# Moving the per-chunk output step of a mixture-of-experts stage out of the last expert, with its square on ScalarE

## The chip, the cores and the metric

One Trainium2 chip, 8 cores. Each core runs the same program on one of the 8 sequences of the batch (4096 tokens of 1024 features); nothing is exchanged between the cores. The time is that of the slowest core, in microseconds of the device.

## The reference

Two layers in a row, each between two layer norms and with a residual. The first is a causal linear attention; the second, where the change lies, is a dense mixture of 8 experts:

```
x = x + _layernorm(attn(_layernorm(x)))                  # kept as x1
t = _layernorm(x)                                        # kept as t
logits = silu(t @ rw1 + rb1) @ rw2 + rb2
w  = softmax over the two largest logits, 0 elsewhere
eh = silu(einsum('td,edh->teh', t, ew1) + eb1)           # 8 experts, 1024 -> 2048
eo = einsum('teh,ehd->ted', eh, ew2) + eb2               # 2048 -> 1024
y  = t + einsum('te,ted->td', w, eo)
out = x + _layernorm(y)
```

Every expert is computed for every token. All sizes are fixed, and the weights are rounded to bfloat16 on their way into SBUF.

## The kernel before

The program has three blocks, one behind the other: A (attention, chunks of 128 tokens), B (router) and C (experts). A leaves x1 in the DRAM tensor x1s (float32) and t in ts (bfloat16), and t also transposed in SBUF as tT. The norm statistics of block A (`emit_ln_stats`, lines 322 to 350) take a sum on VectorE and, beside it, a Square with an accumulated sum on ScalarE (line 328); four times a chunk.

Block C works in 2 groups of 16 chunks (2048 tokens). Its accumulator yac holds one group in SBUF as bfloat16. Per group:

- Start values: for each chunk two small matmuls (line 945) put w @ eb2 into the PSUM tile peo0, and ScalarE copies it to yac (line 961). One tile serves all, so each pair of matmuls waits for the copy before it. The copy of chunk ci also waits for `slot_guard[ci]`, the read of yac's old value.
- 8 experts, each over four blocks of 512 tokens. A block is 128 matmuls of the up projection (line 982) into peh0 and peh1, with 16 SiLU evictions to ehb on ScalarE (line 993), then for each of its 4 chunks 32 matmuls of the down projection (line 1019) into peo0 or peo1 and one VectorE instruction that adds the weighted result to yac (line 1032).
- The weights of the next expert are loaded by GpSimd's queue (lines 844 and 850) once the last use of the tile is over. Group 1 runs the experts in reverse and begins with the expert that group 0 ended on, so nothing is loaded between the groups.

In the last expert of each group the output step of each chunk, `emit_pc`, is emitted in between: behind the accumulation of chunk ci comes the output step of chunk ci - 1, and then `emit_pc_dma` for chunk ci. The step adds t (tc, line 913), takes the statistics (`emit_ln3`: the sum on VectorE, line 865, the square as a VectorE product into the PSUM tile pcsq, line 867, its sum, line 869, four operations on single columns, the Sqrt on ScalarE, line 884, and the reciprocal, line 887), normalizes (line 921), adds x1 in place (line 925) and stores (line 928). `emit_pc_dma` loads x1c (line 900, two buffers by parity) and tc (line 904, one buffer, free once line 913 has read it). The step of chunk 15 follows the expert.

Every engine's instructions, and those DMAs that the sync engine (SP) issues, run in the order in which they are emitted; `Sched.emit` turns dependences on other engines and on DMAs into semaphore waits ahead of an instruction. Line 120 is the place where these waits stand.

Of the kernel before, what the change touches and what calls it, by code (L numbers as in the profile page):

```python
# [8 lines left out]
F32 = mybir.dt.float32  # L9
BF16 = mybir.dt.bfloat16  # L10
I32 = mybir.dt.int32
AF = mybir.ActivationFunctionType
ALU = mybir.AluOpType
AX = mybir.AxisListType

NB, NTOK, E = 8, 4096, 1024
H, D = 16, 64
C = 128
# [141 lines left out]
def build(debug=False, n_chunks=NCH, phases="ABC", stage=999,  # L160
# [33 lines left out]
    with ExitStack() as octx:  # L194
# [618 lines left out]
        with ExitStack() as cctx:  # L813
# [4 lines left out]
            yac = ce(nc.sbuf_tensor("yac", [128, CPG, E], BF16))  # L818
            eb1_sb = ce(nc.sbuf_tensor("eb1_sb", [128, NEXP, KT2], F32))
            eb2_bf = ce(nc.sbuf_tensor("eb2_bf", [NEXP, E], BF16))  # L820
            x1c = ce(nc.sbuf_tensor("x1c", [128, 2, E], F32))
            tc = ce(nc.sbuf_tensor("tc", [128, E], BF16))
            yf = ce(nc.sbuf_tensor("yf", [128, E], F32))
            ylnb = ce(nc.sbuf_tensor("ylnb", [128, E], BF16))
# [2 lines left out]
            peh1 = ce(nc.psum_tensor("peh1", [128, 512], F32))  # L827
            peo0 = ce(nc.psum_tensor("peo0", [128, 1024], F32))
            peo1 = ce(nc.psum_tensor("peo1", [128, 1024], F32))
            pcsq = ce(nc.psum_tensor("pcsq", [128, 1024], F32))  # L830

            s3 = Sched(nc, cctx, "c")
            s3.self_chain = self_chain
# [25 lines left out]
            ew2_lastuse = None  # L859
            t_out_final = []  # L860

            def emit_ln3(src_ap, after_tok, off=0, guards=()):
                c_sx, c_sq, c_m, c_a, c_msq, c_b, c_s, c_rs = (
                    off + i for i in range(8))
                t_sx = s3.emit(V, lambda e: e.reduce_sum(  # L865
                    sc3[:, c_sx:c_sx + 1], src_ap, axis=AX.X), after=after_tok)
                t_mul = s3.emit(V, lambda e: e.tensor_tensor(  # L867
                    pcsq[:, :], src_ap, src_ap, ALU.mult), after=after_tok)
                t_ssq = s3.emit(V, lambda e: e.reduce_sum(  # L869
                    sc3[:, c_sq:c_sq + 1], pcsq[:, :], axis=AX.X),  # L870
                    after=[t_mul])
                t_m = s3.emit(V, lambda e: e.tensor_scalar(
                    sc3[:, c_m:c_m + 1], sc3[:, c_sx:c_sx + 1], 1.0 / E, None,
                    ALU.mult), after=[t_sx])
                t_a = s3.emit(V, lambda e: e.tensor_scalar(
                    sc3[:, c_a:c_a + 1], sc3[:, c_sq:c_sq + 1], 1.0 / E, EPS,
                    ALU.mult, ALU.add), after=[t_ssq])
                t_msq = s3.emit(V, lambda e: e.tensor_tensor(
                    sc3[:, c_msq:c_msq + 1], sc3[:, c_m:c_m + 1],
                    sc3[:, c_m:c_m + 1], ALU.mult), after=[t_m])  # L880
                t_b = s3.emit(V, lambda e: e.tensor_tensor(
                    sc3[:, c_b:c_b + 1], sc3[:, c_a:c_a + 1],
                    sc3[:, c_msq:c_msq + 1], ALU.subtract), after=[t_a, t_msq])
                t_s = s3.emit(S, lambda e: e.activation(  # L884
                    sc3[:, c_s:c_s + 1], sc3[:, c_b:c_b + 1], AF.Sqrt),
                    after=[t_b] + list(guards))
                t_rs = s3.emit(V, lambda e: e.reciprocal(
                    sc3[:, c_rs:c_rs + 1], sc3[:, c_s:c_s + 1]), after=[t_s])
                return ([t_rs], sc3[:, c_rs:c_rs + 1], sc3[:, c_m:c_m + 1])

            slot_guard = [None] * CPG
            peo_guard = [None, None]
            pcdma = {}
            pc = {"x1_rd": [None, None], "x1_od": [None, None],
                  "tc_rd": None, "ob_last": None}

            def emit_pc_dma(cg):
                par = cg % 2
                aftx = [t for t in (pc["x1_rd"][par], pc["x1_od"][par]) if t]
                t_x1c = s3.emit(SY, lambda e, cg=cg, par=par: e.dma_start(  # L900
                    x1c[:, par, :], x1s[cg * C:(cg + 1) * C, :]),
                    after=aftx, dma=f"dpcx{par}")
                aftt = [pc["tc_rd"]] if pc["tc_rd"] else []
                t_tc = s3.emit(SY, lambda e, cg=cg: e.dma_start(
                    tc[:, :], ts_[cg * C:(cg + 1) * C, :]),
                    after=aftt, dma="dpct")
                pcdma[cg] = (t_x1c, t_tc)

            def emit_pc(g, ci, t_yacc_tok):
                cg = g * CPG + ci  # L910
                par = cg % 2
                t_x1c, t_tc = pcdma[cg]
                t_y = s3.emit(V, lambda e, ci=ci: e.tensor_tensor(  # L913
                    yf[:, :], yac[:, ci, :], tc[:, :], ALU.add),
                    after=[t_tc, t_yacc_tok])
                slot_guard[ci] = t_y
                guards = [pc["ob_last"]] if pc["ob_last"] else []
                ln_toks, rs_ap, m_ap = emit_ln3(
                    yf[:, :], [t_y], off=8 * par, guards=guards)
                t_yln = s3.emit(V, lambda e, rs_ap=rs_ap, m_ap=m_ap:  # L920
                                e.tensor_scalar(ylnb[:, :],  # L921
                                                yf[:, :], m_ap, rs_ap,
                                                ALU.subtract, ALU.mult),
                                after=ln_toks)
                t_ob = s3.emit(V, lambda e, par=par: e.tensor_tensor(  # L925
                    x1c[:, par, :], ylnb[:, :], x1c[:, par, :], ALU.add),
                    after=[t_yln, t_x1c])
                t_od = s3.emit(SY, lambda e, cg=cg, par=par: e.dma_start(
                    out[cg * C:(cg + 1) * C, :], x1c[:, par, :]),
                    after=[t_ob], dma=f"dout{par}")  # L930
                pc["x1_rd"][par] = t_ob
                pc["x1_od"][par] = t_od
                pc["tc_rd"] = t_y
                pc["ob_last"] = t_ob

            for g in range(NGRP):
                tok0 = g * TPG
                ch0 = g * CPG
# [29 lines left out]
                elist = list(range(NEXP)) if g == 0 else list(range(NEXP - 1, -1, -1))  # L968
                for ei, eidx in enumerate(elist):
                    first = (g == 0 and ei == 0)  # L970
                    is_last = (ei == NEXP - 1)
                    if not (g == 1 and ei == 0):
                        t_ew2 = load_ew2(eidx, [ew2_lastuse] if ew2_lastuse else [])
                    for t4 in range(TPG // 512):
# [37 lines left out]
                        for sub in range(4):  # L1012
                            ci = t4 * 4 + sub
                            po = (peo0, peo1)[sub % 2]
                            t_mm = None
                            for nh in range(2):
                                for k in range(KT2):
                                    def f(e, sub=sub, nh=nh, k=k, po=po):
                                        return e.matmul(  # L1019
                                            po[:, nh * 512:(nh + 1) * 512],  # L1020
                                            ehb[:, k, sub * 128:(sub + 1) * 128],
                                            ew2_bf[:, k, nh * 512:(nh + 1) * 512],
                                            start=(k == 0), stop=(k == KT2 - 1))
                                    aft = []
                                    if nh == 0 and k == 0:
                                        aft = [t_ehev[KT2 - 1], t_ew2]
                                        if peo_free[sub % 2] is not None:
                                            aft.append(peo_free[sub % 2])
                                    t_mm = s3.emit(T, f, after=aft)
                            ew2_lastuse = t_mm  # L1030
                            def facc(e, ci=ci, po=po, eidx=eidx, ch0=ch0):
                                return e.scalar_tensor_tensor(  # L1032
                                    yac[:, ci, :], po[:, :],
                                    wsb[:, ch0 + ci, eidx:eidx + 1],
                                    yac[:, ci, :], ALU.mult, ALU.add)
                            t_yacc_last[ci] = s3.emit(V, facc,
                                                      after=[t_mm, t_yacc_last[ci]])
                            peo_free[sub % 2] = t_yacc_last[ci]
                            if is_last:
                                if ci >= 1:  # L1040
                                    emit_pc(g, ci - 1, t_yacc_last[ci - 1])
                                emit_pc_dma(g * CPG + ci)
                    if debug and g == 0 and ei == 0 and t4 == TPG // 512 - 1:
                        t_dbgyac = s3.emit(SY, lambda e: e.dma_start(
                            dbg_yac[:, :, :], yac[:, :, :]),
# [1 line left out]
                            dma="ddbg")  # L1047
                        for i in range(CPG):
                            t_yacc_last[i] = t_dbgyac
                emit_pc(g, CPG - 1, t_yacc_last[CPG - 1])  # L1050
                peo_guard = list(peo_free)

            with nc.Block() as blockC:
                s3.flush(blockC, final_tokens=[
                    ("dout0", s3.cnt["dout0"]), ("dout1", s3.cnt["dout1"])] + (
                    [("ddbg", s3.cnt.get("ddbg", 0))] if debug else []))

    return nc
# [42 lines left out]
```

How the kernel before makes its waits and increments, by code:

```python
            def body(eng):  # L112
                waited = {}
                dense = 0
                for waits, fn, semname, inc in recs[ename]:
                    for sname, v in waits:
                        mv = map_tok(sname, v)
                        if waited.get(sname, 0) >= mv:
                            continue
                        eng.wait_ge(sems[sname], mv)
                        waited[sname] = mv
                    inst = fn(eng)
                    if semname == ename:
                        dense += 1
                        if dense in inc_set:
                            inst.then_inc(sems[semname], 1)
                    else:
                        inst.then_inc(sems[semname], inc)
                for sname, v in extra_final:
                    mv = map_tok(sname, v)
                    if waited.get(sname, 0) >= mv:
                        continue
                    eng.wait_ge(sems[sname], mv)
                    waited[sname] = mv
```

## Time and profile before

| | us |
|---|---|
| median of 3 runs | 7074.85 |
| lowest and highest run | 7003.95 and 7723.2 |
| the profiled execution, its own time | 7010.63 |
| its span, slowest core (core 0) | 7009.1 |
| spans of the other cores | 6987.1 to 7002.5 |
| TensorE busy | 4944.0 (71%) |
| VectorE busy | 1373.7 (20%) |
| ScalarE busy | 1354.5 (19%) |
| mean granted TensorE clock, core 0 | 0.816 |

Everything below is core 0 of the profiled execution, with times in us from the start of its span. Block C begins near 3000. The share of an engine's busy time is over all three blocks; what a part of the change is worth has to be read from the stretch in which it lies, by who waits for whom there. The granted clock is the share of TensorE's full 2.4 GHz: 0.50 is 1.2 GHz. The idle time in front of a group of instructions is put down to whatever released the instruction.

### The profile page before, as it was taken

Reading aid. Unit: us, or ns where it says so; the run is one execution under the profiler, and the core shown is the slowest. Engines: PE = TensorE matmul, PEld = TensorE weight load, DVE = VectorE, ACT = ScalarE, POOL = GpSimd, SP = SyncE. Lnnn points to the kernel's source line nnn. Section 1 sums busy time; section 2 is a strip of 40 time slices with the busy share of each in tenths; the row PEclk is TensorE's granted clock in tenths of the full one; section 3 lists DMA queues with packets and bytes.
Section 4 is the critical chain, followed back from the end, with each engine's and each line's share of the span. In section 5 each row is a group of like instructions: output and inputs, shape, how many; then the busy total and the mean of one; then the engine's idle time right before and its main releaser. Section 6 shows DMA issues by size and latency. Waiting matters only on the chain.

```text
span 7009.1 us, 62232 instructions; the slowest of 8 cores (6987.1 to 7009.1 us)
## 1 busy us (share of the span) xinstructions
PE 4944.0 (71%) x23024; PEld 2252.0 (32%) x23024; DVE 1373.7 (20%) x2636; ACT 1354.5 (19%) x1973; POOL 508.8 (7%) x427
## 2 busy tenths in 40 slices
PE   4444444444444445569999999986599999999965
PEld 1222222222222222224444444432244444444422
DVE  1222222222222221210000000023200000000034
ACT  1222211111211222221111112211211111222211
POOL 1111221111111110000000000000000000000000
PEclk6666666666666666679999999998799999999987
DMA  3010000000000001033113320231102221122211
GB/s 62 25 28 21 21 21 22 21 21 21 22 21 29 24 21 22 1 53 49 23 27 49 49 36 13 49 66 58 45 9 41 48 49 25 25 49 49 45 57 63
DMA packets 92121, 241.45 MB, mean 34 GB/s; under 512 B 7528, under 2 KB 7784, under 8 KB 91824
## 3 DMA queue, kind: packets, MB, share of 16 engines
q0 software_dynamic: 53952, 136.61, 12.0%
q1 hardware_dynamic: 37872, 100.86, 4.4%
q8 instruction: 189, 3.10, 0.2%
q14 instruction: 108, 0.88, 0.0%
HBM read 332.12 MB, written 41.94 MB: 53 GB/s over the span
## 4 chain that ended last, share of the span: by engine, by line
PE 45%; DMA 6%; DVE 4%; ACT 1%; issue 1%; SPq 0%; DVEq 0%; ACTq 0%; POOLq 0%
PE peo L1019 23%; PE peh L982 21%; DMA ew_bf<-ew 4%; DMA tc<-ts 2%; ACT ehb L993 1%; DVE pcsq L867 1%; DVE yf L913 1%; DVE sc L869 1%; DVE sc L865 1%; PE peo L945 0%; DVE x1c L925 0%; ACT yac L961 0%; DVE ylnb L921 0%; DVE yac L1032 0%; ACT L884 0%
## 5 line engine op out<-in xcount | busy, mean ns | idle before, releaser
L982 PE MATMUL peh<-tT,ew_bf 128*128 128x512 bf16 x8192 | 1796.3, 381 | 179.5 <-ACT ehb L993 175.3
L1019 PE MATMUL peo<-ew_bf,ehb 128*128 128x512 bf16 x8192 | 1780.2, 379 | 77.5 <-ACT ehb L993 57.1
L993 ACT ACTIVATE ehb<-peh,eb_sb 128x512 bf16<-128x512 f32 x1024 | 704.2, 688 | 2697.9 <-PE peh L982 2696.7
L982 PEld LDWEIGHTS peh<-tT,ew_bf 128*128 128x128 bf16 x8192 | 804.2, 98 | 1163.2 <-issue 210.4
L1019 PEld LDWEIGHTS peo<-ew_bf,ehb 128*128 128x128 bf16 x8192 | 797.3, 98 | 1060.4 <-issue 111.1
L1032 DVE SCALAR_TENSOR_TENSOR yac<-peo,wsb,yac 128x1024 bf16<-128x1024 f32 x256 | 328.7, 1284 | 3265.7 <-PE peo L1019 3261.9
L542 DVE TENSOR_TENSOR eT<-pm,trium 128x128 bf16<-128x128 f32 x512 | 149.4, 292 | 845.5 <-PE pm L535 845.5
L547 PE MATMUL pbig<-vb,eT 128*128 128x64 bf16 x512 | 108.8, 213 | 280.5 <-DVE eT L542 280.5
L662 PE MATMUL ptr<-identbf,sb_o 128*128 128x128 bf16 x256 | 32.4, 307 | 336.6 <-DVE sb_o L651 336.6
L844 POOL DMA_DIRECT2D ew_bf<-ew x15 | 13.2, 878 | 3206.6 <-PE peh L982 3206.6
L429 PE MATMUL pbig<-Wq_bf,ln1T 128*128 128x512 bf16 x512 | 181.8, 533 | 40.0 <-ACT ln1T L420 40.0
L602 PE MATMUL ptr<-identbf,sb_o 128*128 128x128 bf16 x256 | 32.4, 307 | 248.1 <-DVE sb_o L594 248.1
L519 PE MATMUL ptr<-identbf,kro 128*128 128x128 bf16 x256 | 32.0, 305 | 245.4 <-POOL kro L373 243.5
L612 PE MATMUL pbig<-Wo_bf,qT 128*128 128x512 bf16 x512 | 174.5, 502 | 40.3 <-ACT qT L605 40.3
L345 ACT ACT_TABLE_LOAD x32 | 41.1, 1283 | 813.6 <-DVE scol L341 813.6
L363 POOL TENSOR_TENSOR rt<-qs,sinb 128x512 f32<-128x512 f32 x32 | 40.5, 1265 | 2108.6 <-ACT qs L447 2108.6
L535 PE MATMUL pm<-qT,kTt 64*128 64x128 bf16 x512 | 144.7, 283 | 40.0 <-ACT kTt L522 40.0
L547 PEld LDWEIGHTS pbig<-vb,eT 128*128 128x128 bf16 x512 | 53.5, 104 | 361.2 <-issue 361.2
L415 PE MATMUL ptr<-identbf,ln1b 128*128 128x128 bf16 x256 | 32.4, 306 | 166.8 <-DVE ln1b L408 166.8
L729 PE MATMUL pr<-tT,rw_bf 128*128 128x512 bf16 x512 | 132.1, 426 | 18.2 <-DMA rw_bf<-rw 17.7
L493 DVE CAST vb<-pbig 128x1024 bf16<-128x1024 f32 x32 | 39.2, 1225 | 497.8 <-PE pbig L459 497.8
L662 PEld LDWEIGHTS ptr<-identbf,sb_o 128*128 128x128 bf16 x256 | 24.8, 138 | 345.1 <-issue 345.1
(134 smaller groups left out, 3134.5 us busy)
## 6 DMA issues: line engine op xcount, KB each, us to landing
ew_bf<-ew POOLq DMA_DIRECT2D x30, 4096.0 KB, 28.7
xb<-x SPq DMA_DIRECT2D x32, 512.0 KB, 4.4
x1s<-x1b SPq DMA_DIRECT2D x32, 512.0 KB, 3.1
x1c<-x1s SPq DMA_DIRECT2D x32, 512.0 KB, 4.4
out<-x1c SPq DMA_DIRECT2D x32, 512.0 KB, 3.0
cosb<-cosr SPq DMA_DIRECT2D x32, 256.0 KB, 3.1
sinb<-sinr SPq DMA_DIRECT2D x32, 256.0 KB, 3.5
ts<-sb_o SPq DMA_DIRECT2D x32, 256.0 KB, 2.1
```

What stands on the lines that cost most here:

```text
L429: return e.matmul(pbig0[:, nh * 512:(nh + 1) * 512], ln1T[:, k, :], Wq_bf[:, k, nh * 512:(nh + 1) * 512], start=(k == 0), stop=(k == KT - 1))
L535: e.matmul(pe_slot[:, 128:256], kTt[po:po + 64, tile, :], qT[po:po + 64, tile, :], start=True, stop=True),
L542: e.tensor_tensor(eT[:, slot, 0:128], pe_slot[:, 128:256], trium[:, 0:128], ALU.mult),
L547: t_intra_last = s.emit(T, lambda e, h=h, slot=slot: e.matmul(pbig1[:, h * 64:(h + 1) * 64], eT[:, slot, 0:128], vb[:, h * 64:(h + 1) * 64 ...
L612: return e.matmul(pbig0[:, nh * 512:(nh + 1) * 512], qT[:, k, :], Wo_bf[:, k, nh * 512:(nh + 1) * 512], start=(k == 0), stop=False)
L729: return e.matmul(pr[:, :], rw1_bf[:, k, m * 128:(m + 1) * 128], tT[:, k, t8 * 512:(t8 + 1) * 512], start=(k == 0), stop=(k == KT - 1))
L865: t_sx = s3.emit(V, lambda e: e.reduce_sum(sc3[:, c_sx:c_sx + 1], src_ap, axis=AX.X), after=after_tok)
L867: t_mul = s3.emit(V, lambda e: e.tensor_tensor(pcsq[:, :], src_ap, src_ap, ALU.mult), after=after_tok)
L982: return e.matmul(ph[:, :], ew1_bf[:, k, m * 128:(m + 1) * 128], tT[:, k, tstart:tstart + 512], start=(k == 0), stop=(k == KT - 1))
L993: e.activation(ehb[:, m, :], ph[:, :], AF.Silu, bias=eb1_sb[:, eidx, m:m + 1]),
L1019: return e.matmul(po[:, nh * 512:(nh + 1) * 512], ehb[:, k, sub * 128:(sub + 1) * 128], ew2_bf[:, k, nh * 512:(nh + 1) * 512], start=(k == ...
L1032: return e.scalar_tensor_tensor(yac[:, ci, :], po[:, :], wsb[:, ch0 + ci, eidx:eidx + 1], yac[:, ci, :], ALU.mult, ALU.add)
```

## The change

The output step leaves the last expert. A loop over the 16 chunks of the group follows the eight experts. In it both loads of a chunk, x1c and tc, wait for the adder of the chunk before (`t_prev_out`) and for the landing of its store (`t_prev_od`); x1c has one buffer instead of two. The square is taken on ScalarE, as an activation with an accumulated sum that writes its elements into tc, and pcsq is gone. The guards that held the Sqrt behind the last adder are gone too; the statistics use the same 8 columns for each chunk. Debug branches are left out here.

```diff
-            x1c = ce(nc.sbuf_tensor("x1c", [128, 2, E], F32))
+            x1c = ce(nc.sbuf_tensor("x1c", [128, E], F32))
-            pcsq = ce(nc.psum_tensor("pcsq", [128, 1024], F32))
...
-                t_mul = s3.emit(V, lambda e: e.tensor_tensor(
-                    pcsq[:, :], src_ap, src_ap, ALU.mult), after=after_tok)
-                t_ssq = s3.emit(V, lambda e: e.reduce_sum(
-                    sc3[:, c_sq:c_sq + 1], pcsq[:, :], axis=AX.X),
-                    after=[t_mul])
+                t_sq = s3.emit(S, lambda e: e.activation(
+                    tc[:, :], src_ap, AF.Square,
+                    accum_out=sc3[:, c_sq:c_sq + 1]), after=after_tok)
...
-                    after=[t_b] + list(guards))
+                    after=[t_b])
...
-                            if is_last:
-                                if ci >= 1:
-                                    emit_pc(g, ci - 1, t_yacc_last[ci - 1])
-                                emit_pc_dma(g * CPG + ci)
...
-                emit_pc(g, CPG - 1, t_yacc_last[CPG - 1])
+                for ci in range(CPG):
+                    cg = ch0 + ci
+                    aft_in = ([t_prev_out] if t_prev_out else []) + (
+                        [t_prev_od] if t_prev_od else [])
+                    t_x1c = s3.emit(SY, lambda e, cg=cg: e.dma_start(
+                        x1c[:, :], x1s[cg * C:(cg + 1) * C, :]),
+                        after=aft_in, dma="dpcx")
+                    t_tc = s3.emit(SY, lambda e, cg=cg: e.dma_start(
+                        tc[:, :], ts_[cg * C:(cg + 1) * C, :]),
+                        after=aft_in, dma="dpct")
+                    t_y = s3.emit(V, lambda e, ci=ci: e.tensor_tensor(
+                        yf[:, :], yac[:, ci, :], tc[:, :], ALU.add),
+                        after=[t_tc, t_yacc_last[ci]] + ...)
+                    slot_guard[ci] = t_y
+                    ln_toks, rs_ap, m_ap = emit_ln3(yf[:, :], [t_y])
+                    t_yln = s3.emit(V, ... tensor_scalar(ylnb, yf, m_ap, rs_ap,
+                                    ALU.subtract, ALU.mult), after=ln_toks)
+                    t_ob = s3.emit(V, lambda e: e.tensor_tensor(
+                        x1c[:, :], ylnb[:, :], x1c[:, :], ALU.add),
+                        after=[t_yln, t_x1c])
+                    t_od = s3.emit(SY, lambda e, cg=cg: e.dma_start(
+                        out[cg * C:(cg + 1) * C, :], x1c[:, :]),
+                        after=[t_ob], dma="dout")
+                    t_prev_out = t_ob
+                    t_prev_od = t_od
                 peo_guard = list(peo_free)
```

## Rows read from the trace of the kernel before

**Rows 1.** The page's part 4, the chain that ended last, by line: share of the span.

```profile
PE peo L1019 23%; PE peh L982 21%; DMA ew_bf<-ew 4%; DMA tc<-ts 2%; ACT ehb L993 1%; DVE pcsq L867 1%; DVE yf L913 1%; DVE sc L869 1%; DVE sc L865 1%; PE peo L945 0%; DVE x1c L925 0%; ACT yac L961 0%; DVE ylnb L921 0%; DVE yac L1032 0%; ACT L884 0%
```

**Rows 2.** Busy time by stage: an ordinary expert, group 0's last, group 1's last.

```profile
core 0: us, PE busy (x) PEld busy (x) DVE busy (x) ACT busy (x) POOL busy (x), PEclk, DMA share, GB/s
4416.90:4643.90 227.00, 221.87 (x1025) 99.92 (x1026) 20.54 (x16) 44.02 (x64) 2.02 (x2) 1.00 0.23 38
4643.90:5012.00 368.10, 228.46 (x1026) 100.87 (x1024) 143.49 (x191) 56.24 (x87) 1.14 (x1) 0.82 0.23 65
6635.10:7009.10 374.00, 229.34 (x1025) 101.14 (x1022) 145.58 (x193) 56.25 (x87) 1.14 (x1) 0.81 0.23 66
```

**Rows 3.** Instruction groups of group 0's last expert: busy, mean ns, idle before.

```profile
L982 PE MATMUL peh<-tT,ew_bf 128*128 128x512 bf16 x512 | 116.9, 391 | 87.3 <-ACT ehb L993 87.3
...
L913 DVE TENSOR_TENSOR yf<-yac,tc 128x1024 f32<-128x1024 bf16 x16 | 19.6, 1226 | 51.6 <-DMA tc<-ts 50.9 <-DVE yac L1032 0.7
```

**Rows 4.** Timeline, one chunk of the tail: start us, duration, instruction, [idle before <-releaser].

```profile
4985.44 0.38 SPq L900 DMA_DIRECT2D x1c<-x1s  x1
...
4990.53 1.23 DVE L913 TENSOR_TENSOR yf<-yac,tc 128x1024 f32<-128x1024 bf16 x1 [4.14 <-DMA tc<-ts]
...
4997.47 0.81 DVE L921 TENSOR_SCALAR ylnb<-yf,sc 128x1024 bf16<-128x1024 f32 x1
...
4998.45 1.23 DVE L925 TENSOR_TENSOR x1c<-ylnb,x1c 128x1024 f32<-128x1024 bf16 x1 [0.17 <-DVE ylnb L921]
...
4999.75 0.34 SPq L928 DMA_DIRECT2D out<-x1c  x1
...
5000.18 0.38 SPq L900 DMA_DIRECT2D x1c<-x1s  x1
...
5000.61 0.78 SPq L904 DMA_DIRECT2D tc<-ts  x1
```

**Rows 5.** DMA issues, us to landing: page's part 6, then the last store alone.

```profile
out<-x1c SPq DMA_DIRECT2D x32, 512.0 KB, 3.0
...
sinb<-sinr SPq DMA_DIRECT2D x32, 256.0 KB, 3.5
...
ts<-sb_o SPq DMA_DIRECT2D x32, 256.0 KB, 2.1
...
tc<-ts SPq DMA_DIRECT2D x32, 256.0 KB, 4.5
...
out<-x1c SPq DMA_DIRECT2D x1, 512.0 KB, 2.6
```

**Rows 6.** Timeline of SP's queue in the first stage.

```profile
1522.69 0.33 SPq L656 DMA_DIRECT2D ts<-sb_o  x1
...
1523.55 0.45 SPq L394 DMA_DIRECT2D sinb<-sinr  x1
```

**Rows 7.** Timelines of VectorE and ScalarE in the first stage, the norm of x1b.

```profile
931.97 1.23 DVE L636 TENSOR_TENSOR x1b<-sb_o,xb 128x1024 f32<-128x1024 bf16 x1 [0.17 <-DVE sb_o L632]
...
933.29 1.06 ACT L328 ACTIVATE dump<-x1b 128x1024 bf16<-128x1024 f32 x1 [2.41 <-DVE x1b L636]
...
936.30 0.81 DVE L651 TENSOR_SCALAR sb_o<-x1b,scol 128x1024 bf16<-128x1024 f32 x1
```

**Rows 8.** Instruction groups of ScalarE over the whole span: table loads and Sqrt.

```profile
L447 ACT ACT_TABLE_LOAD x32 | 41.1, 1283 | 190.8 <-PE pbig L429 190.8
...
L345 ACT ACT_TABLE_LOAD x32 | 41.1, 1283 | 813.6 <-DVE scol L341 813.6
...
L345 ACT ACTIVATE scol<-scol 128x1 f32<-128x1 f32 x128 | 26.0, 203 | 118.3 <-DVE scol L341 118.0
```

**Rows 9.** Timelines at the end of group 0 and at the end of the kernel.

```profile
5012.00 1.01 ACT L961 CAST yac<-peo 128x1024 bf16<-128x1024 f32 x1 [0.23 <-ACT sc L884]
...
5013.14 1.23 DVE L925 TENSOR_TENSOR x1c<-ylnb,x1c 128x1024 f32<-128x1024 bf16 x1 [0.17 <-DVE ylnb L921]
...
7006.19 0.34 SPq L928 DMA_DIRECT2D out<-x1c  x1
```

More of the change, by code:

```diff
@@ L860, in build, with emit_ln3 @@
             t_out_final = []
-            def emit_ln3(src_ap, after_tok, off=0, guards=()):
-                c_sx, c_sq, c_m, c_a, c_msq, c_b, c_s, c_rs = (
-                    off + i for i in range(8))
+            def emit_ln3(src_ap, after_tok):
+                c_sx, c_sq, c_m, c_a, c_msq, c_b, c_s, c_rs = range(8)
                 t_sx = s3.emit(V, lambda e: e.reduce_sum(
                     sc3[:, c_sx:c_sx + 1], src_ap, axis=AX.X), after=after_tok)
-                t_mul = s3.emit(V, lambda e: e.tensor_tensor(
-                    pcsq[:, :], src_ap, src_ap, ALU.mult), after=after_tok)
-                t_ssq = s3.emit(V, lambda e: e.reduce_sum(
-                    sc3[:, c_sq:c_sq + 1], pcsq[:, :], axis=AX.X),
-                    after=[t_mul])
+                t_sq = s3.emit(S, lambda e: e.activation(
+                    tc[:, :], src_ap, AF.Square,
+                    accum_out=sc3[:, c_sq:c_sq + 1]), after=after_tok)
                 t_m = s3.emit(V, lambda e: e.tensor_scalar(
@@ L876, in emit_ln3 @@
                     sc3[:, c_a:c_a + 1], sc3[:, c_sq:c_sq + 1], 1.0 / E, EPS,
-                    ALU.mult, ALU.add), after=[t_ssq])
+                    ALU.mult, ALU.add), after=[t_sq])
                 t_msq = s3.emit(V, lambda e: e.tensor_tensor(
@@ L892, in build @@
             peo_guard = [None, None]
[L893 to L934, printed above, removed]
+            t_prev_out = None
+            t_prev_od = None
+            t_prev_dbg = None
             for g in range(NGRP):
@@ L970, in build @@
                     first = (g == 0 and ei == 0)
-                    is_last = (ei == NEXP - 1)
                     if not (g == 1 and ei == 0):
@@ L1049, in build @@
                             t_yacc_last[i] = t_dbgyac
-                emit_pc(g, CPG - 1, t_yacc_last[CPG - 1])
+                for ci in range(CPG):
[10 more added lines that the diff above has]
+                        yf[:, :], yac[:, ci, :], tc[:, :], ALU.add),
+                        after=[t_tc, t_yacc_last[ci]] +
+                              ([t_prev_dbg] if t_prev_dbg else []))
+                    slot_guard[ci] = t_y
+                    if debug:
+                        t_prev_dbg = s3.emit(SY, lambda e, cg=cg: e.dma_start(
+                            dbg_y[cg * C:(cg + 1) * C, :], yf[:, :]),
+                            after=[t_y], dma="ddbg")
+                    ln_toks, rs_ap, m_ap = emit_ln3(yf[:, :], [t_y])
+                    t_yln = s3.emit(V, lambda e, rs_ap=rs_ap, m_ap=m_ap:
+                                    e.tensor_scalar(ylnb[:, :], yf[:, :],
+                                                    m_ap, rs_ap,
+                                                    ALU.subtract, ALU.mult),
+                                    after=ln_toks)
+                    t_ob = s3.emit(V, lambda e: e.tensor_tensor(
[4 more added lines that the diff above has]
+                        after=[t_ob], dma="dout")
+                    t_out_final.append(t_od)
+                    t_prev_out = t_ob
+                    t_prev_od = t_od
@@ L1051, in build @@
                 peo_guard = list(peo_free)
             with nc.Block() as blockC:
-                s3.flush(blockC, final_tokens=[
-                    ("dout0", s3.cnt["dout0"]), ("dout1", s3.cnt["dout1"])] + (
+                s3.flush(blockC, final_tokens=[("dout", s3.cnt["dout"])] + (
                     [("ddbg", s3.cnt.get("ddbg", 0))] if debug else []))
```

## The prediction

> **What bounds the kernel now.** I read the chain of waits first: the matmuls of the expert stage carry most of it, and "DMA tc<-ts" and lines 865 to 925, the per-chunk tail that the change moves, show up as small shares [rows 1]. A share over the whole span prices nothing, so next the busy time by stage [rows 2]. An ordinary expert takes 227.0 us and TensorE is busy 222 us of it at a granted clock of 1.00. The last expert of group 0 with its tail takes 368.1 us until ScalarE begins group 1's start values (5012.0), the last of group 1 takes 374.0 us to the end; TensorE is busy 228 and 229 us in them at a clock of 0.82 and 0.81. So each tail costs 141 or 147 us above an ordinary expert. These two stretches are all that the change touches.
>
> Then who keeps TensorE idle there [rows 3]: 87.3 us before line 982, all for ScalarE's SiLU of line 993. ScalarE is not busy then; its queue is in order, and the Sqrt of chunk 2 (6, 10) stands ahead of the next block's SiLU. The Sqrt waits for VectorE, which waits 51.6 us in all for tc. One chunk of the tail [rows 4]: the adder of line 925 releases line 928; 0.43 us later line 900 is issued, 0.43 us later line 904; VectorE starts line 913 at 4990.53, 5.09 us after line 900; line 925 ends at 4999.68, 9.15 us after 913 began; the next line 900 starts at 5000.18. Period: 5000.18 - 4985.44 = 14.74 us. TensorE has the matmuls of a chunk done long before (it is the one that waits), so the tail sets the pace, and its loads are hidden neither behind a previous chunk nor behind matmuls, because tc is single.
>
> **What the change takes away.** Without the tail inside it the last expert is an ordinary one: 227.0 us [rows 2], then the accumulation of chunk 15, 1.28 us plus 0.1 of wait (1.4). Gone with it are the Sqrt/SiLU switches inside the expert and TensorE's slow restarts; both lie inside the 368.1 and 374.0 us that I subtract, and are not counted again.
>
> **What it adds: a serial loop of 16 chunks per group.** Nothing covers it. In group 0 the start-value casts (line 961) stand on ScalarE behind all 16 Squares and Sqrts, the second start-value matmul waits for the first cast, and all matmuls of group 1 wait behind it; in group 1 nothing is left to do. What is queued on SP behind the waiting line 900 is only the tc load and the next store; the weight loads are on GpSimd's queue and need nothing before group 1's second expert. One period, from adder end to adder end:
>
> 1. Adder to line 928: 0.07 us (4999.68 to 4999.75) [rows 4].
> 2. Line 900 now waits for that store to land. Its landing is 3.0 us in the median, where loads follow it, and 2.6 us at the very end, where nothing does [rows 5]. In the loop nothing does: 2.6, upper end 3.0. Wake-up of SP 0.09, as line 913 after its load.
> 3. Line 900, then 904, then tc lands and 913 starts. Before: 5.09 us, with the 512 KB store issued 0.43 us ahead, so 1,280 KB land together. Now only 768 KB. The trace has no such pair alone. Upper end: 5.09 as it stands. Lower end: the pace of stores, 256 KB in 2.1 and 512 KB alone in 2.6 us [rows 5], so 0.5 us for each further 256 KB: 3.1, with wake-up and the later second issue 3.3. The nearest row is the first stage's trio of 256 KB each: ts issued at 1522.69, sinb at 1523.55 and landing in 3.5 us, so 768 KB in 4.36 us with nothing ahead [rows 5, 6]. I take 4.3.
> 4. VectorE from line 913 to the adder's end: 9.15 us before. The square moves to ScalarE, and two passes of VectorE over the row (lines 867 and 869) go. The first stage has the new form: x1b is ready at 933.20 and line 651 starts at 936.30, 3.10 us, with the Square (1.06 us) beside VectorE's own reduction [rows 7]. The same stretch before, from the end of line 913 (4991.76) to line 921 (4997.47), is 5.71 us [rows 4]. So 9.15 - 2.61 = 6.54 us; the Square costs nothing while the reduction covers it, and 0.1 to 0.2 where it doesn't.
>
> Sum: 0.07 + 2.6 + 0.09 + 4.3 + 6.54 = 13.6 us a chunk. With all ends: 12.6 to 14.8. The store's landing, hidden before under the loads, now eats what ScalarE and the emptier queue give back.
>
> A page's fit for step 2 and 3: the Trainium skill, "DMA: Bandwidth & Descriptors", section "Anatomy of one DMA — SWDGE (gpsimd) path", gives about 2.0 us fixed plus bytes over 436 GB/s, for the other kind of queue. An estimate by that page: 3.2 us for the store, 3.8 for the loads, 13.7 a chunk and 7153 us in all; the trace has the store alone at 2.6 against its 3.2, so it runs a little dear here.
>
> Does the Square make ScalarE switch tables? In the first stage 128 Sqrts and as many Squares alternate, and there are 32 table loads at the Sqrt and 32 at the SiLU, one each per chunk [rows 8], so Square is served by both. The loop pays one switch of 1.28 us, at its first Sqrt.
>
> The first chunk of a loop needs no load time: its x1c and tc were issued long before (in group 0 nothing holds them, in group 1 only group 0's last store). It takes 6.54 + 1.28 = 7.8 us, after 0.2 from the accumulation.
>
> **The sum.** Group 0, to the first cast: 227.0 + 1.4 + 0.2 + 7.8 + 15 x 13.6 = 440.4, less 2.4 since the cast starts at 5012.00 where the adder ends at 5014.37 [rows 9]: 438.0 against 368.1, +69.9. The start values behind it are the same in both. Group 1: 440.4 + 3.0 (adder's end at 7006.12 to the end of the span, 7009.1) = 443.4 against 374.0: +69.4. Together +139.3 on the profiled execution's 7010.6: **7150 us**, +2.0%. The middle of the runs shown, 7074.85, is 0.9% above that execution (the lowest is 7003.95); after scatters likewise, which I put into the upper end, not the centre.
>
> **Rivals.**
> - Loads and store keep their price (3.0 and 5.09): 14.8 a chunk, 30 x 1.2 = +36: 7186 us, +2.5%, plainly slower. For it: the median tc landing is 4.5 us [rows 5]. Against: the store ahead is gone. It decides from 13.63 us a chunk on (140 us in all), which is where my sum stands.
> - Loads at the pace of stores (3.3): 12.6 a chunk, -30: 7120 us, +1.6%, within 2%. Against: cosb and sinb took longer than that.
> - Square and Sqrt each switch the table: 1.28 for the Sqrt and some 1.2 of the Square's own that the reduction doesn't cover, 2.5 a chunk, +75: 7225 us. Against it: 32 loads at the Sqrt for 128 Sqrts [rows 8].
> - Not slower at all: group 0's loop runs beside group 1's matmuls. Then group 0 goes from 368.1 to 228.4, -139.7, and with group 1's +69.4 the kernel takes 6940 us, 1% faster. It would need ScalarE's casts ahead of the Squares in the queue; the order of emission says no. The other road to no change is a period of 13.6 - 139.3/30 = 9.0 us, that is, loads beside VectorE's work, which the waits of lines 900 and 904 on the last store exclude.
>
> **How the numbers follow.** My forecast (13.2 to 14.1 a chunk, 7138 to 7165) 0.51, half of it on each side of 2%; loads at the old price 0.25; loads at store pace 0.15; table switches 0.04; hidden loop 0.03; something else, faster, 0.02. About 2% is what a measurement of this kernel can tell from no change. Slower by more: 0.25 + 0.25 + 0.04 = 0.54; within 2%: 0.26 + 0.15 + 0.03 = 0.44; faster 0.02. The range takes in both bounds of the chunk, 7120 and 7186, with 10 us below for the shorter DMA ends and 40 above for the scatter of runs: 7110 to 7225.
>
> **What would show it.** In the profile after: the last experts at 227 us and a clock of 1.00; then 15 periods of 13.6 us per group with TensorE idle and the clock at 0.50; SP's line for x1c issued some 2.7 us after the one for out; VectorE's yf starting 4.3 us after that; yf to the adder's end 6.5 us; one table load per loop. I am wrong if the loads after a landed store take 3.5 or 5 us, if the Square lasts longer than the reduction covers, or if any matmul of group 1 runs inside group 0's loop.

## The result, and the profile after

| | before | after |
|---|---|---|
| lowest run of 10, us | 7003.95 | 7136.32 |
| median of all 10, us | 7019.26 | 7656.36 |
| ratio of the means of the runs that count | | 1.0203 (95%: 1.014 to 1.0266) |

The change makes the kernel 2.0% slower; from lowest run to lowest run it is 1.9%. In 6 of the 10 runs of after and 3 of before, and in the profiled execution of after as well, the cores of one die or of both were granted a lower TensorE clock for part of the time, so the ratio and all times below leave such runs out, and after is read on core 7, whose die kept its clock. The first view is the span and mean granted clock of that core, with the median of each die:

```profile
core 7: 7133.9 us, clock 0.809
die 0 (median of its cores): 7339.8 us, clock 0.779
die 1 (median of its cores): 7128.8 us, clock 0.809
```

Core 7 took 7002.5 us in the profile of before, so it ends 131.4 us (1.9%) later now. Where they are: the busy time by stage of core 7, for the last expert of group 0 and then for the stretch up to the first start-value cast (the columns are those of [rows 2]).

```profile
core 7: us, PE busy (x) PEld busy (x) DVE busy (x) ACT busy (x) POOL busy (x), PEclk, DMA share, GB/s
4633.90:4860.10 226.20, 221.64 (x1025) 99.82 (x1024) 20.53 (x16) 44.00 (x64) 1.14 (x1) 1.00 0.12 19
4860.10:5068.80 208.70, 0.49 (x2) 0.00 (x0) 83.42 (x143) 22.92 (x49) 0.00 (x0) 0.51 0.26 94
```

The last expert is an ordinary one again: 226.2 us, clock 1.00, where it was 368.1 us with its tail [rows 2]. Behind it TensorE does next to nothing for 208.7 us (0.49 us busy, clock 0.51). Who waits for whom in the loop: in total, number of times, the longest:

```profile
PE peo L901 <- ACT yac L917: 216.9, 7, 209.4
...
DVE yf L1011 <- DMA tc<-ts: 103.1, 15, 7.0
```

The second start-value matmul waits 209.4 us for the first cast, as the order on ScalarE has it. One period of the loop, in order of time (compare [rows 4]):

```profile
4983.84 1.23 DVE L1011 TENSOR_TENSOR yf<-yac,tc 128x1024 f32<-128x1024 bf16 x1 [6.78 <-DMA tc<-ts]
4985.15 1.06 ACT L865 ACTIVATE tc<-yf 128x1024 bf16<-128x1024 f32 x1 [10.68 <-DVE yf L1011]
4985.16 1.22 DVE L863 TENSOR_REDUCE sc<-yf 128x1 f32<-128x1024 f32 x1
4986.12 0.18 ACT L865 ACTIVATION_READ_ACCUMULATOR tc<-yf 128x1 f32 x1
...
4989.16 1.23 DVE L1026 TENSOR_TENSOR x1c<-ylnb,x1c 128x1024 f32<-128x1024 bf16 x1 [0.17 <-DVE ylnb L1022]
4990.45 0.34 SPq L1029 DMA_DIRECT2D out<-x1c  x1
4993.16 0.32 SPq L1005 DMA_DIRECT2D x1c<-x1s  x1
4993.53 0.42 SPq L1008 DMA_DIRECT2D tc<-ts  x1
4997.22 1.23 DVE L1011 TENSOR_TENSOR yf<-yac,tc 128x1024 f32<-128x1024 bf16 x1 [6.84 <-DMA tc<-ts]
```

Line 1029 is the store, 1005 and 1008 are the loads, 1011 reads tc. The store is issued 0.06 us after the adder's end (4990.39); the load of x1c 2.71 us after the store; line 1011 starts 4.06 us after that load; from its start to the adder's end (4983.84 to 4990.39) VectorE takes 6.55 us. Period: 4997.22 - 4983.84 = 13.38 us. The Square with its sum is done at 4986.30, before VectorE's reduction of line 863 is (4986.38). The landings of the three DMAs on core 7, in the median:

```profile
x1c<-x1s SPq DMA_DIRECT2D x32, 512.0 KB, 3.3
out<-x1c SPq DMA_DIRECT2D x32, 512.0 KB, 2.6
...
tc<-ts SPq DMA_DIRECT2D x32, 256.0 KB, 3.6
```

The store lands in 2.6 us, where it took 3.0, and tc in 3.6, where it took 4.5 [rows 5]. ScalarE's groups from the first loop on:

```profile
L865 ACT ACTIVATE tc<-yf 128x1024 bf16<-128x1024 f32 x32 | 33.8, 1057 | 385.3 <-DVE yf L1011 385.3
...
L880 ACT ACTIVATE sc<-sc 128x1 f32<-128x1 f32 x32 | 6.5, 203 | 40.1 <-DVE sc L877 40.1
...
L880 ACT ACT_TABLE_LOAD x2 | 2.6, 1283 | 2.5 <-DVE sc L877 2.5
```

32 Squares and 32 Sqrts, and two table loads at the Sqrt: one per loop. Last, where the two loops end on core 7:

```profile
5068.48 0.20 ACT L880 ACTIVATE sc<-sc 128x1 f32<-128x1 f32 x1 [1.29 <-DVE sc L877]
5068.82 1.01 ACT L917 CAST yac<-peo 128x1024 bf16<-128x1024 f32 x1
...
7130.96 0.34 SPq L1029 DMA_DIRECT2D out<-x1c  x1
```

### The profile page after: what moved, and what is told of

Same layout as the page of the kernel before. It is cut to its first block, busy times and chain, and to the rows that moved or that the text cites. A ratio compares the mean times of both kernels' runs of the same rounds, so it can differ in the third digit from the quotient of the medians.

```text
span 7511.0 us, 62252 instructions; the slowest of 8 cores (7119.7 to 7511.0 us)
## 1 busy us (share of the span) xinstructions
PE 5309.2 (71%) x23024; PEld 2339.5 (31%) x23024; DVE 1294.5 (17%) x2572; ACT 1374.6 (18%) x2025; POOL 508.2 (7%) x427
## 4 chain that ended last, share of the span: by engine, by line
PE 52%; DMA 3%; DVE 2%; ACT 1%; issue 1%; SPq 0%; DVEq 0%; ACTq 0%; POOLq 0%
PE peo L974 26%; PE peh L937 25%; DMA tc<-ts 1%; DMA out<-x1c 1%; DMA ew_bf<-ew 1%; ACT ehb L948 1%; DVE yf L1011 1%; DVE sc L863 1%; DVE x1c L1026 1%; PE peo L901 0%; ACT yac L917 0%; DVE ylnb L1022 0%; SPq L1005 0%; DVEq L120 0%; ACT sc L880 0%
## 5 line engine op out<-in xcount | busy, mean ns | idle before, releaser
L974 PE MATMUL peo<-ew_bf,ehb 128*128 128x512 bf16 x8192 | 1969.8, 408 | 68.9 <-ACT ehb L948 65.5
L937 PE MATMUL peh<-tT,ew_bf 128*128 128x512 bf16 x8192 | 1973.7, 409 | 0.0
L974 PEld LDWEIGHTS peo<-ew_bf,ehb 128*128 128x128 bf16 x8192 | 841.2, 103 | 1197.4 <-issue 721.1
L937 PEld LDWEIGHTS peh<-tT,ew_bf 128*128 128x128 bf16 x8192 | 847.0, 103 | 1116.8 <-issue 634.7
L901 PE MATMUL peo<-eb_bf,wTsb 8*128 8x512 bf16 x64 | 31.8, 596 | 254.6 <-ACT yac L917 246.6
L558 PE MATMUL pS<-vb,kro 128*64 128x64 bf16 x512 | 133.2, 260 | 0.0
```

The costliest lines, as they stand in the source:

```text
L558: t_state_last = s.emit(T, lambda e, h=h, po=po: e.matmul(pS[po:po + 64, (h // 2) * 64:(h // 2) * 64 + 64], kro[:, h * 64:(h + 1) * 64], v ...
L937: return e.matmul(ph[:, :], ew1_bf[:, k, m * 128:(m + 1) * 128], tT[:, k, tstart:tstart + 512], start=(k == 0), stop=(k == KT - 1))
L974: return e.matmul(po[:, nh * 512:(nh + 1) * 512], ehb[:, k, sub * 128:(sub + 1) * 128], ew2_bf[:, k, nh * 512:(nh + 1) * 512], start=(k == ...
```

## The experiments

"The changed kernel" stands for the kernel after. Each timeline is of the slowest core of its profile, in group 0.

### The store's landing taken out of the loop

From the changed kernel:

```diff
-            x1c = ce(nc.sbuf_tensor("x1c", [128, E], F32))
+            x1c = ce(nc.sbuf_tensor("x1c", [128, 2, E], F32))
...
-                    aft_in = ([t_prev_out] if t_prev_out else []) + (
-                        [t_prev_od] if t_prev_od else [])
+                    par = cg % 2
+                    aft_in = [t_prev_out] if t_prev_out else []
+                    aft_x = aft_in + (
+                        [t_prev_od[par]] if t_prev_od[par] else [])
...
```

The load of x1c waits for `aft_x`, that of tc for `aft_in` alone.

> The changed kernel with two x1c buffers: the loads of the next chunk wait for the adder only, and for the store of two chunks ago. Theory A (the serial loop sets the price, term by term): the 2.6 us landing of the store and its wake-up go out of the period (2.71 us from line out to line x1c become 0.4), but the loads have the store in front of them again and cost 5.1 instead of 4.06 us. Period 0.07 + 0.4 + 5.1 + 6.55 = 12.1 us instead of 13.4, 30 x 1.3 = 39 us less than the changed kernel: about 7097, ratio to before 1.013. Theory B (the store's landing is covered by something else and only the idle ScalarE/TensorE behind the loop matters): no change from 7136, period 13.4. Theory C (each term is independent of the others): loads stay at 4.06, period 11.1, 7067.

Measured: 7093.07 to 7100.38 us, ratio to before 1.0124 (1.0099 to 1.0149). The timeline of one period:

```profile
4987.39 0.34 SPq L1031 DMA_DIRECT2D out<-x1c  x1
4987.82 0.39 SPq L1007 DMA_DIRECT2D x1c<-x1s  x1
4988.26 0.78 SPq L1010 DMA_DIRECT2D tc<-ts  x1
4993.00 1.22 DVE L1013 TENSOR_TENSOR yf<-yac,tc 128x1024 f32<-128x1024 bf16 x1 [5.68 <-DMA tc<-ts]
...
4999.62 0.34 SPq L1031 DMA_DIRECT2D out<-x1c  x1
```

From store to store 12.23 us instead of 13.38. The load of x1c follows the store after 0.43 us instead of 2.71, and line 1013 now starts 5.18 us after it, not 4.06. So of the 2.28 us that the missing wait gives, 1.12 go back to the loads, which have the store beside them again. (The issue of tc's load also takes 0.78 us here and 0.42 in the changed kernel; how much of the 1.12 us that is, the run does not separate.) Theory A holds; B (the store's landing costs nothing) and C (the terms don't depend on each other) are out. The run also gives the price that the third step of the prediction had to bound: the same two loads take 5.2 us behind a store and 4.1 us alone.

### The square back on VectorE

From the changed kernel:

```diff
-                t_sq = s3.emit(S, lambda e: e.activation(
-                    tc[:, :], src_ap, AF.Square,
-                    accum_out=sc3[:, c_sq:c_sq + 1]), after=after_tok)
+                t_mul = s3.emit(V, lambda e: e.tensor_tensor(
+                    pcsq[:, :], src_ap, src_ap, ALU.mult), after=after_tok)
+                t_sq = s3.emit(V, lambda e: e.reduce_sum(
+                    sc3[:, c_sq:c_sq + 1], pcsq[:, :], axis=AX.X),
+                    after=[t_mul])
```

> The changed kernel with the square back on VectorE (product into PSUM and its sum, as before). Theory A: two passes of VectorE come back into every period, 2.61 us: 13.4 becomes 16.0 us, 32 x 2.6 = 84 us more, about 7220, ratio 1.029. Rival (VectorE's passes were not on the chain in the loop, or ScalarE's Square costs as much by its waits): period 13.4 to 14, ratio 1.019 to 1.022.

Measured: 7218.23 to 7235.42 us, ratio 1.0308 (1.0281 to 1.0335). One period in its timeline:

```profile
4991.58 0.34 SPq L1033 DMA_DIRECT2D out<-x1c  x1
4994.26 0.32 SPq L1009 DMA_DIRECT2D x1c<-x1s  x1
...
4998.35 1.23 DVE L1015 TENSOR_TENSOR yf<-yac,tc 128x1024 f32<-128x1024 bf16 x1 [6.84 <-DMA tc<-ts]
...
5007.57 0.34 SPq L1033 DMA_DIRECT2D out<-x1c  x1
```

15.99 us from store to store, 2.61 more than 13.38. 32 times that is 84; from lowest run to lowest run it is 7218.23 - 7136.32 = 82 us. The two passes of the square lie on the chain in full, and the change would cost 3.1% without the move to ScalarE: its two parts work against each other.

### The loads of the next chunk beside VectorE's work

The loop stays where the change put it. The loads of the next chunk are emitted behind the reading of tc and ahead of the store, tc first; x1c has two buffers, and the Square's elements go to ylnb.

```diff
                     slot_guard[ci] = t_y
+                    t_tc_rd[0] = t_y
+                    if ci + 1 < CPG:
+                        pc_loads(cg + 1)
...
-                    tc[:, :], src_ap, AF.Square,
+                    ylnb[:, :], src_ap, AF.Square,
```

> The changed kernel with the loads of the next chunk issued as soon as tc has been read (two x1c buffers, the Square's elements into ylnb): the loop stays behind the expert, but its DMAs lie beside VectorE's work. Theory A: the period is VectorE's own 6.55 us plus 0.1, so 30 x 6.7 = 202 us less than the changed kernel: about 6935, ratio 0.989, a loop behind the expert is then cheaper than the interleaved step of before. Rival (the DMAs and SP's queue are the bound, tc and x1c in line behind a store): period 9 us or more, ratio over 1.0.

Measured: 6934.06 to 6939.87 us, ratio 0.9899 (0.9874 to 0.9924): 1% faster than before. The timeline of one period:

```profile
4950.16 1.23 DVE L1022 TENSOR_TENSOR yf<-yac,tc 128x1024 f32<-128x1024 bf16 x1 [0.17 <-DVE x1c L1040]
4951.46 0.32 SPq L898 DMA_DIRECT2D tc<-ts  x1
...
4952.94 0.32 SPq L901 DMA_DIRECT2D x1c<-x1s  x1
...
4955.48 1.22 DVE L1040 TENSOR_TENSOR x1c<-ylnb,x1c 128x1024 f32<-128x1024 bf16 x1 [0.17 <-DVE ylnb L1036]
...
4956.88 1.23 DVE L1022 TENSOR_TENSOR yf<-yac,tc 128x1024 f32<-128x1024 bf16 x1 [0.17 <-DVE x1c L1040]
```

The period is 6.72 us (4950.16 to 4956.88), and VectorE has no gap: line 1022 starts 0.18 us behind the adder's end. 30 x (13.4 - 6.7) is 201 us, measured 202 (7136.32 - 6934.06). So most of the loop's price was the DMAs in the chain; without them even a loop with no matmul beside it is cheaper than the interleaved step of before. That is not yet a comparison of like with like, as the step of before has its own loads in the chain and its square on VectorE; the last pair of experiments gives it.

### The kernel before with only the square moved

```diff
-                t_mul = s3.emit(V, lambda e: e.tensor_tensor(
-                    pcsq[:, :], src_ap, src_ap, ALU.mult), after=after_tok)
-                t_ssq = s3.emit(V, lambda e: e.reduce_sum(
-                    sc3[:, c_sq:c_sq + 1], pcsq[:, :], axis=AX.X),
-                    after=[t_mul])
+                t_ssq = s3.emit(S, lambda e: e.activation(
+                    ylnb[:, :], src_ap, AF.Square,
+                    accum_out=sc3[:, c_sq:c_sq + 1]),
+                    after=list(after_tok) + list(guards))
```

> The kernel before with only the square moved to ScalarE (elements into ylnb). Theory A: in the interleaved step the period is serial too (adder, store and loads issued, tc lands, VectorE), so it falls by 2.61 us from 14.7 to 12.1: 3 chunks of 4 are exposed in each block and the fourth lies beside the up projection, so 32 x 3/4 x 2.6 = 63 us less than before plus the last chunks: ratio about 0.991. Rival (ScalarE's queue, with the Square as a second wait ahead of the SiLU, gives it back): ratio 1.0 or more.

Measured: a single run that counts, 6922.35 us; the runs of before beside it took 6998.61 to 7019.22, so it is 1.1 to 1.4% faster, with no interval. VectorE's timeline in it:

```profile
4695.26 1.28 DVE L1030 SCALAR_TENSOR_TENSOR yac<-peo,wsb,yac 128x1024 bf16<-128x1024 f32 x1 [0.17 <-DVE x1c L923]
4700.61 1.23 DVE L911 TENSOR_TENSOR yf<-yac,tc 128x1024 f32<-128x1024 bf16 x1 [4.07 <-DMA tc<-ts]
...
4707.33 1.28 DVE L1030 SCALAR_TENSOR_TENSOR yac<-peo,wsb,yac 128x1024 bf16<-128x1024 f32 x1 [0.17 <-DVE x1c L923]
```

The period (line 1030 to line 1030) is 12.07 us instead of 14.7, as expected, but the gain is 76 to 97 us and not 63. That miss is in my count of steps: the step of a block's fourth chunk does not lie beside the up projection. It is emitted behind the first accumulation of the next block, so from the second block on four steps stand in a row, and the gain is 32 x 2.6 = 84 us. The stretch from the last accumulation of the expert before to group 1's first start-value cast bears it out: on core 7 it took 366.9 us before (4640.00 to 5006.88) and takes 324.9 here (4636.07 to 4961.00), 42 us less a group. The prediction did not depend on this count, since it took the two stretches of before whole.

The run also splits the change in two. In the changed kernel the same stretch takes 434.9 us (4633.96 to 5068.82). So the square's move is worth 42 us a group, and the move of the step out of the expert, with each load held behind the store, costs 110.

### The kernel before with early loads

The loads of chunk ci + 1 are emitted behind the reading of tc of chunk ci, ahead of its store, and tc's before x1c's.

```diff
                 slot_guard[ci] = t_y
+                pc["tc_rd"] = t_y
+                if ci + 1 < CPG:
+                    emit_pc_dma(cg + 1)
...
-                                emit_pc_dma(g * CPG + ci)
+                                if ci == 0:
+                                    emit_pc_dma(g * CPG)
```

> The kernel before with the loads of the next chunk issued as soon as tc has been read, ahead of the store; square still on VectorE. Theory A (the loads behind the store set the pace of the interleaved step): VectorE's own 9.15 + 1.45 us for a chunk remain, 10.6 instead of 14.7. In the last expert TensorE then waits some 15 us for the first SiLU of each of three blocks, and the tail behind the last matmul is about 29 us: 227 + 45 + 29 = 301 instead of 368 a group, about 6875, ratio 0.981. Rival (ScalarE's queue with its table switches, not the loads, holds TensorE): ratio 0.995 to 1.0.

Measured: 6912.59 and 6931.27 us, ratio 0.9879 (0.9858 to 0.99). TensorE's timeline: the second, third and fourth block of group 0's last expert from their third tile on, then the second start-value matmul; the brackets hold the wait.

```profile
4727.07 25.65 PE L984 MATMUL peh<-tT,ew_bf 128*128 128x512 bf16 x112 [15.95 <-ACT ehb L995]
...
4805.10 25.89 PE L984 MATMUL peh<-tT,ew_bf 128*128 128x512 bf16 x112 [20.10 <-ACT ehb L995]
...
4883.44 25.97 PE L984 MATMUL peh<-tT,ew_bf 128*128 128x512 bf16 x112 [19.89 <-ACT ehb L995]
...
4970.30 1.01 PE L947 MATMUL peo<-eb_bf,wTsb 8*128 8x512 bf16 x2 [27.05 <-ACT yac L963]
```

The waits are 16, 20 and 20 us, and the second start-value matmul waits 27. The first is what I had worked out (15); the others are the blocks with four steps of the experiment above. It gains 1.2%, not 1.9%: the cause holds, the size was off. The stretch to the first cast takes 318 us on core 7 (4637.05 to 4954.94) and 321 on core 0, not 301. The longer waits explain 11 us of that, and about 4.5 lie in the three runs of 112 matmuls behind the waits, which take 25.65 to 25.97 us each where they take 24.33 without a wait (the last view of the next experiments). The rival is not borne out in its size (0.995 to 1.0); the wait is seen at ScalarE's SiLU, but early loads shorten it.

### Both edits, and both with the step four chunks late

The first has the two edits above together. In the second the step of chunk ci - 4 is emitted ahead of the accumulation of chunk ci, and four steps follow the expert:

```diff
+                            if is_last and ci >= LAG:
+                                emit_pc(g, ci - LAG, t_yacc_last[ci - LAG])
                             def facc(e, ci=ci, po=po, eidx=eidx, ch0=ch0):
```

> The kernel before with early loads and the Square on ScalarE. Theory A: 6.55 + 1.45 = 8.0 us a chunk, near TensorE's 7 a chunk; some 7 us of wait in each of three blocks and a tail of 17 us: 265 a group, about 6805, ratio 0.971. Rival (more instructions of ScalarE ahead of the SiLUs, with two table switches a block, cost as much as they save): no better than the run with early loads alone.

> As the one before, but each chunk's step is emitted four chunks late, ahead of the accumulation, so that all four Sqrts of a block stand before TensorE's up projection of the next block ends. Theory A: no wait of TensorE inside the last expert (up to 3 us a block for table switches), four steps of 6.7 us exposed behind it: 227 + 9 + 28 = 264 a group, about 6800, ratio 0.970, about the same as with the short lag: what is saved inside is paid behind. Rival (steps ahead of the accumulation hold PSUM and stall TensorE): slower than the run with the short lag by 20 us or more.

Measured for the first: 6830.15 to 6848.82 us, ratio 0.9762 (0.9747 to 0.9777), clearly less gain than the 0.971 expected. For the second: 6782.14 and 6787.28 us, against 7005.18 to 7010.38 for before in the same series, about 3.2% faster, with no interval. TensorE's timeline of the first, read as above:

```profile
4701.89 25.98 PE L982 MATMUL peh<-tT,ew_bf 128*128 128x512 bf16 x109 [8.15 <-ACT ehb L993]
...
4769.77 1.86 PE L982 MATMUL peh<-tT,ew_bf 128*128 128x512 bf16 x4 [9.62 <-ACT ehb L993]
...
4837.84 26.27 PE L982 MATMUL peh<-tT,ew_bf 128*128 128x512 bf16 x110 [9.62 <-ACT ehb L993]
...
4911.93 1.01 PE L945 MATMUL peo<-eb_bf,wTsb 8*128 8x512 bf16 x2 [18.47 <-ACT yac L961]
```

And of the second:

```profile
4698.44 27.79 PE L983 MATMUL peh<-tT,ew_bf 128*128 128x512 bf16 x128
...
4758.99 24.33 PE L983 MATMUL peh<-tT,ew_bf 128*128 128x512 bf16 x112 [0.48 <-ACT ehb L994]
...
4816.07 24.33 PE L983 MATMUL peh<-tT,ew_bf 128*128 128x512 bf16 x112 [0.48 <-ACT ehb L994]
...
4900.25 1.01 PE L946 MATMUL peo<-eb_bf,wTsb 8*128 8x512 bf16 x2 [30.49 <-ACT yac L962]
```

With both edits the waits fall from 16 and 20 to 8 and 10 us (7 expected a block); with the late step 0.5 us is left. The second start-value matmul waits 18.5 us with the short lag and 30.5 us with four steps behind the expert. The late step gains more inside than it pays behind: I had expected "about the same", and it is 43 to 67 us better. Inside the expert it saves 26 us of waits a group and some 5 us in the matmuls behind them: 112 of them take 24.33 us instead of up to 26.27 (the view of the first shows 109 or 110, since some records are missing). Behind the expert it pays 12 us more. It is the fastest version found, 5% below the changed kernel, and the rival (slower by 20 us or more) is out.

These runs also price the place of the step, with early loads and ScalarE's square in all. The stretch from the last accumulation of the expert before to the first cast takes, on core 7, 334.0 us with the loop behind the expert (4623.05 to 4957.06), 277.6 with the step interleaved (4639.60 to 4917.22) and 256.9 with it four chunks late (4639.58 to 4896.49). So the loop behind the expert stays dear by 56 to 77 us a group even when no DMA is in its chain; over the whole kernel it is 85 to 110 us above the interleaved version, which was run in another series.

## Why the prediction was right

It said 7150 us by +139.3 us on the profiled execution, +2.0%; the ratio is 1.0203, and core 7 ends 131.4 us later. That both read 2.0% is in part luck: the ratio is made of means, and 7223.71 us is among the runs counted for after; lowest to lowest, and on core 7, it is 1.9%. The mechanism was right term by term:

- **The last experts.** 227.0 us were put for one; it took 226.2.
- **The store.** 0.07 + 2.6 + 0.09 = 2.76 us from the adder's end to the load of x1c; measured 2.77. The last store of before, the only one with nothing behind it, was the right row.
- **The loads.** 4.3 taken between 3.3 and 5.09; measured 4.06. This is the term that was off, by 0.24 us in the period shown. The trio of the first stage that stood for it has three DMAs, one of them a store; that two loads are cheaper for this reason was not tested. The estimate by the page of the Trainium skill that the prediction cites is 3.8 us, as far off on the other side, and its 3.2 us for the store is 0.6 more than this trace has; its total of 13.7 comes out near because the two errors partly cancel.
- **VectorE.** 6.54 us predicted, 6.55 measured. The first stage has the same statistics in the same form, and its duration carried over.
- **The period.** 13.6 against 13.38 in the one shown. From the first store of group 0's loop (4869.53) to its last (5071.33) are 15 periods, 201.8 us, 13.45 each; 204.0 were put. In group 1 it is 202.2 (6928.72 to 7130.96).
- **Table loads.** One per loop, as worked out from 32 loads for 128 Sqrts.
- **Nothing covers the loop.** The first cast starts at 5068.82, 0.14 us behind the end of the last Sqrt: ScalarE's queue holds it.
- **The sum.** The 15 periods of each loop are 2.2 and 1.8 us shorter than put, 4 of the 8 us by which the forecast is too high. Most of the rest is that the sum was made on core 0 and the result is read on core 7. There group 1's old tail took 376.3 us (6626.2 to 7002.5), not 374.0, and the new last experts are 0.8 us shorter than 227.0, 3.9 us together; group 0's old tail, at 366.9 instead of 368.1, takes 1.2 back. About 1 us lies outside these stretches.

The rivals. The old price of loads and store (14.8 a chunk) is out, though the first experiment shows its mechanism: loads do cost 5.2 us behind a store, but in the changed loop none is in front of them. The stores' pace (12.6), the table switches and the hidden loop are out by the period, by the two table loads and by the wait of 209.4 us. That the ratio's interval reaches to both sides of 2% answers to the forecast, which stood on that line.

What the prediction did not follow up is its own sentence that the loads are hidden "neither behind a previous chunk nor behind matmuls". The experiments did: early loads take 202 us out of the changed kernel, about half of what its two loops cost (208.7 us for group 0's), and 74 to 98 us out of the kernel before. The reason that the prediction gives, "because tc is single", is wrong. tc has one buffer in all of these versions and its load is hidden in the changed loop all the same; what held the loads was their place on SP's queue, behind a store that waits for the adder.

## What to carry to other kernels

When a step is moved to where nothing covers it, write down one period from release to release, and look for each term's own row: a DMA with nothing behind it, a pair with something in front, the same instructions in an earlier stage. A wait for a store's landing ahead of the next load cost here what the landing added (2.3 us) less what the load gained with no store beside it (1.1 us). Before moving a serial step, ask which of its terms need be in the series at all: issuing the next loads once the old tile was read halved the period, with the same single buffer for tc. Then compare the place of the step with everything else equal: interleaved with the matmuls, the step was still 56 us a group cheaper than behind them.

## What the runs showed of the hardware

- Two loads of 512 and 256 KB, issued one after the other on SP: their consumer starts 4.06 us after the first issue with nothing in front, and 5.18 us with a 512 KB store issued 0.43 us ahead. The store lands in 2.6 us alone and in 3.0 with the loads behind it.
- The issue of the same load of tc on SP's queue took 0.78 us right behind a store and a load of 512 KB each (the run without the store's wait) and 0.42 us behind the load alone (the changed kernel). The place in the row is not all of it: sinb's load, third in a row of 256 KB transfers, took 0.45 us [rows 6]. What decides it, no run separates.
- A table load cost its 1.28 us and no more here, where ScalarE was idle before: the changed loop's first chunk took 7.8 us from line 1011 (4861.63) to the adder's end (4869.45), the later ones 6.55.
- After waits of 16 to 20 us TensorE's matmuls began at the lower level of the clock (run with early loads: granted clock 0.50 from 4724.00 to 4727.00 in the wait, 0.66 over the first 3.9 us behind it, 4727.07 to 4731.00, then 1.00), and 112 matmuls of 512 columns took 25.65 to 25.97 us. After a wait of 0.48 us they took 24.33 us at 1.00 (the late step). So each such wait cost 1.3 to 1.6 us more than itself.
